# Two cross-attention and FFN layers: two normalisations moved to ScalarE, the one-hot table in its own transfer, orders, PSUM homes and zero matmuls rearranged

## The diff under test

The first two layernorms are normalised on ScalarE (`Identity` with scale rstd and bias -mean * rstd); VectorE negates the mean, and GpSimd multiplies it by rstd after its power. The one-hot table, 32 partitions x 224, has a transfer and a semaphore of its own ahead of the other constants. The order of every engine's pieces, the homes and the zero matmuls are replaced; SyncE loads the side weights first, both halves of x ahead of the attention weights, as the lists show. The counts of `FILL` add up to 17 before and 32 after.

```diff
-FILL = {("sa", 0): 7, ("x0", 0): 1, ("t0", 0): 2, ("q0", 1): 2, ("w0", 1): 2, ("x2", 1): 1, ("r1", 1): 1, ("sr", 0): 1}
+NORMALISED_ON_ACT = {(0, 0), (0, 1), (1, 0), (1, 1)}
+FILL = {
+    ("sa", 0): 5, ("bl", 0): 6, ("x0", 0): 1, ("q0", 1): 3, ("s0", 0): 1, ("m0", 1): 2, ("ka1", 0): 2,
+    ("g1", 0): 1, ("m1", 0): 1, ("s1", 0): 1, ("m1", 1): 4, ("w1", 0): 1, ("o1", 0): 3, ("r1", 1): 1,
+}
...
     "sp": """
-        lx/0 lc/0 ls/0 lk0/0 lq0/0 lx/1 le/0 bl/0 lk1/0 bm/0 lv0/0 bt/0 lr/0 lb/0 lp/0 lf/0 lv1/0 tf/0 tg/0 tu/0
-        tw/0 tx/0 ya/0 yb/0 ya/1 yb/1
+        ls/0 lc/0 lx/0 lx/1 lq0/0 lk0/0 le/0 bl/0 lv0/0 bm/0 lv1/0 bt/0 lr/0 lk1/0 lb/0 lf/0 lp/0 tu/0 tf/0 tg/0
+        tw/0 tx/0 ya/0 yb/0 ya/1 yb/1
...
     "act": """
-        x0/0 bl/0 q0/0 x0/1 es/0 k0/0 q0/1 t0/0 z0a/0 z0b/0 et/0 w0/0 t0/1 d0/0 v0/0 we0/0 we1/0 we2/0 z0b/1
-        z0a/1 w0/1 we3/0 x1/0 d0/1 v0/1 sf0/0 g/0 sf1/0 e0/0 x1/1 h/0 e1/0 g/1 sf2/0 sf3/0 e0/1 sp/0 e1/1 h/1
+        k0/0 n0b/0 x0/0 n0b/1 bl/0 q0/0 x0/1 es/0 q0/1 t0/0 z0b/0 z0a/0 et/0 w0/0 d0/0 v0/0 t0/1 we0/0 we1/0
+        we2/0 we3/0 z0a/1 z0b/1 n1b/0 x1/0 w0/1 sf0/0 d0/1 sf1/0 sf2/0 g/0 v0/1 e0/0 sf3/0 sp/0 e1/0 n1b/1 h/0
...
     "dve": """
-        n0a/0 k0/0 sa/0 n0b/0 n0a/1 ka0/0 n0b/1 q0/0 bl/0 m0/0 q0/1 ka1/0 m0/1 a0/0 va0/0 d0/0 g0/0 f0/0 r0/0
-        we0/0 we1/0 o0/0 n1a/0 n1b/0 d0/1 x1/0 r0/1 g/0 o0/1 n1a/1 n1b/1 we2/0 x1/1 we3/0 g/1 b/0 e2/0 sf/0 sp/0
+        k0/0 sa/0 n0a/0 n0a/1 bl/0 ka0/0 q0/0 m0/0 q0/1 va0/0 m0/1 d0/0 a0/0 g0/0 r0/0 f0/0 o0/0 n1a/0 we0/0
+        we1/0 we2/0 ka1/0 x1/0 d0/1 va1/0 g/0 r0/1 we3/0 o0/1 n1a/1 sf/0 x1/1 g/1 sp/0 b/0 e2/0 e3/0 n2a/0 b/1
...
     "pe": """
-        sa/0 bl/0 x0/0 ka0/0 q0/0 x0/1 m0/0 q0/1 t0/0 s0/0 z0/0 ka1/0 m0/1 w0/0 va0/0 t0/1 d0/0 g0/0 v0/0 f0/0
-        r0/0 s0/1 z0/1 o0/0 w0/1 d0/1 x1/0 v0/1 r0/1 g/0 ea0/0 o0/1 eb1/0 eb0/0 ea1/0 x1/1 h/0 eb2/0 eb0/1 b/0
+        sa/0 bl/0 x0/0 ka0/0 q0/0 x0/1 m0/0 q0/1 t0/0 s0/0 z0/0 va0/0 m0/1 w0/0 v0/0 d0/0 g0/0 r0/0 f0/0 t0/1
+        o0/0 s0/1 z0/1 va1/0 ka1/0 w0/1 x1/0 v0/1 d0/1 eb0/0 g/0 r0/1 ea0/0 ea1/0 o0/1 eb1/0 h/0 ea3/0 ea2/0
...
-                    pool.tensor_tensor(rstd[n][:, tiles(c)], ve[n][:, tiles(c)], neghalf[:, tiles(c)],
-                                       ALU.pow).then_inc(ln_rstd[n], 1)
+                    ins = pool.tensor_tensor(rstd[n][:, tiles(c)], ve[n][:, tiles(c)], neghalf[:, tiles(c)], ALU.pow)
+                    if (n, c) in NORMALISED_ON_ACT:
+                        chain.link(ins)
+                        ins = pool.tensor_tensor(shift[n][:, tiles(c)], mv[n][:, tiles(c), 0], rstd[n][:, tiles(c)], ALU.mult)
+                    ins.then_inc(ln_rstd[n], 1)
...
             act.dma_start(rel_s[:], rel).then_inc(ld_rel, 16)
-            act.dma_start(con_s[:], con).then_inc(ld_con, 16)
+            act.dma_start(onehot[:], con[0:NB, 0:NL]).then_inc(ld_oh, 16)
+            act.dma_start(con_s[:], con[:, NL:CW]).then_inc(ld_con, 16)
...
+            def normalised(n):
+                def piece(c):
+                    act.wait_ge(ln_rstd[n], c + 1)
+                    for i in range(first_tile(c), first_tile(c) + I):
+                        act.activation(xn[n][:, i], xs[n][:, i], ACT.Identity, scale=rstd[n][:, i:i + 1],
+                                       bias=shift[n][:, i:i + 1]).then_inc(xn_ready[n][c], 1)
+                return piece
...
                     ts = tiles(c)
+                    if (n, c) in NORMALISED_ON_ACT:
+                        chain.did(dve.tensor_scalar(mv[n][:, ts, 0], mv[n][:, ts, 0], -1.0, None, ALU.mult))
                     dve.tensor_scalar(ve[n][:, ts], mv[n][:, ts, 1], EPS, None, ALU.add).then_inc(ln_var[n], 1)
...
             def bias_lines(c):
                 free("bl", c)
-                pe.wait_ge(ld_con, 16)
+                pe.wait_ge(ld_oh, 16)
                 pe.wait_ge(ld_rel, 16)
```

More of the change, by code:

```diff
@@ L60, in constants @@
     rows = np.arange(P)
+    oh = np.zeros((P, NL))
+    oh[bucket(S - 1 - np.arange(NL)), np.arange(NL)] = 1
+    c["onehot"] = oh
     c["ident"] = np.eye(P)
@@ L68, in constants @@
     c["dsum"] = ones.reshape(P, -1)
-    oh = np.zeros((P, NL))
-    oh[bucket(S - 1 - np.arange(NL)), np.arange(NL)] = 1
-    c["onehot"] = oh
     c["first"] = np.tile(np.arange(E, 0, -1)[None, :], (P, 1))
@@ L92 @@
 for _text in """
[L93 to L97, removed]
+    bl 1 | ea0 5 4 | eb0 6 2 | ea1 1 5 | eb1 6 4 | c3 1 3 | c1 7 5 | c0 5 1 | c2 0 4 | pb 5 4 | pa 2 3 | x0 6 6
+    q0 7 7 | t0 0 1 | s0 2135 6451 | w0 7 4 | d0 6 1 | v0 2 3 | x1 6 5 | h 3 4 | x2 2 4 | q1 6 4 | t1 7 1
+    s1 5301 4536 | w1 7 4 | d1 0 1 | v1 2 3 | x3 1 3 | l 7 4 | sa 4 | ka0 3 | m0 1625 5460 | g0 6 | va0 0 | f0 7
+    r0 0 4 | o0 02 30 | ka1 3 | va1 0 | g 2 5 | b 0 6 | ea2 1 2 | eb2 6 5 | ea3 7 1 | eb3 2 4 | g1 3 | m1 2051 3564
+    f1 6 | r1 1 4 | o1 02 42 | sr 6
 """.replace("\n", "|").split("|"):
@@ L113 @@
     "pool": """
-        n0a/0 n0a/1 kb0/0 n1a/0 n1a/1 e0/0 kb1/0 e1/0 e0/1 e1/1 n2b/0 n2a/0 n2a/1 ub/0 n2b/1 n3a/0 n3a/1 c2/0
-        c0/0 c1/0 c3/0 c0/1 c2/1 c1/1 yb/0 ya/0
+        n0a/0 n0a/1 kb0/0 n1a/0 kb1/0 e0/0 n1a/1 e1/0 e0/1 e1/1 n2a/0 n2b/0 n2b/1 n2a/1 ub/0 n3a/0 n3a/1 c3/0
+        c0/0 c2/0 c1/0 c1/1 c0/1 c2/1 ya/0 yb/0
     """,
     "act": """
-        x0/0 bl/0 q0/0 x0/1 es/0 k0/0 q0/1 t0/0 z0a/0 z0b/0 et/0 w0/0 t0/1 d0/0 v0/0 we0/0 we1/0 we2/0 z0b/1
-        z0a/1 w0/1 we3/0 x1/0 d0/1 v0/1 sf0/0 g/0 sf1/0 e0/0 x1/1 h/0 e1/0 g/1 sf2/0 sf3/0 e0/1 sp/0 e1/1 h/1
@@ L120 @@
-        tg/0 tf/0 tx/0 x2/0 tw/0 q1/0 x2/1 q1/1 t1/0 z1a/0 z1b/0 t1/1 z1a/1 z1b/1 v1/0 w1/0 w1/1 d1/0 d1/1 v1/1
-        x3/0 l/0 x3/1 c2/0 c0/0 l/1 c1/0 c3/0 c0/1 c2/1 c1/1 c3/1
+        k0/0 n0b/0 x0/0 n0b/1 bl/0 q0/0 x0/1 es/0 q0/1 t0/0 z0b/0 z0a/0 et/0 w0/0 d0/0 v0/0 t0/1 we0/0 we1/0
+        we2/0 we3/0 z0a/1 z0b/1 n1b/0 x1/0 w0/1 sf0/0 d0/1 sf1/0 sf2/0 g/0 v0/1 e0/0 sf3/0 sp/0 e1/0 n1b/1 h/0
+        x1/1 tg/0 g/1 e0/1 tx/0 e1/1 h/1 tf/0 tw/0 x2/0 q1/0 x2/1 t1/0 q1/1 z1a/0 z1b/0 w1/0 t1/1 d1/0 v1/0
@@ L122 @@
+        z1a/1 z1b/1 w1/1 d1/1 v1/1 x3/0 l/0 c3/0 x3/1 c0/0 l/1 c2/0 c1/0 c1/1 c0/1 c2/1 c3/1
     """,
     "dve": """
-        n0a/0 k0/0 sa/0 n0b/0 n0a/1 ka0/0 n0b/1 q0/0 bl/0 m0/0 q0/1 ka1/0 m0/1 a0/0 va0/0 d0/0 g0/0 f0/0 r0/0
-        we0/0 we1/0 o0/0 n1a/0 n1b/0 d0/1 x1/0 r0/1 g/0 o0/1 n1a/1 n1b/1 we2/0 x1/1 we3/0 g/1 b/0 e2/0 sf/0 sp/0
-        e3/0 n2a/0 b/1 e2/1 a1/0 n2b/0 e3/1 n2a/1 n2b/1 g1/0 m1/0 va1/0 m1/1 f1/0 tf/0 tg/0 tx/0 tw/0 d1/0 d1/1
-        r1/0 r1/1 o1/0 n3a/0 o1/1 n3b/0 n3a/1 x3/0 n3b/1 l/0 x3/1 sr/0 c2/0 l/1 c0/0 c1/0 c3/0 c0/1 c2/1 c1/1
@@ L128 @@
-        c3/1 yb/0 ya/0 ya/1 yb/1
+        k0/0 sa/0 n0a/0 n0a/1 bl/0 ka0/0 q0/0 m0/0 q0/1 va0/0 m0/1 d0/0 a0/0 g0/0 r0/0 f0/0 o0/0 n1a/0 we0/0
+        we1/0 we2/0 ka1/0 x1/0 d0/1 va1/0 g/0 r0/1 we3/0 o0/1 n1a/1 sf/0 x1/1 g/1 sp/0 b/0 e2/0 e3/0 n2a/0 b/1
+        e2/1 n2b/0 a1/0 e3/1 n2a/1 g1/0 n2b/1 m1/0 f1/0 tf/0 m1/1 d1/0 tx/0 tw/0 r1/0 tg/0 o1/0 n3a/0 d1/1 n3b/0
+        r1/1 x3/0 o1/1 l/0 n3a/1 n3b/1 sr/0 x3/1 l/1 c3/0 c0/0 c2/0 c1/0 c1/1 c0/1 c2/1 c3/1 ya/0 yb/0 ya/1 yb/1
     """,
     "pe": """
-        sa/0 bl/0 x0/0 ka0/0 q0/0 x0/1 m0/0 q0/1 t0/0 s0/0 z0/0 ka1/0 m0/1 w0/0 va0/0 t0/1 d0/0 g0/0 v0/0 f0/0
@@ L132 @@
-        r0/0 s0/1 z0/1 o0/0 w0/1 d0/1 x1/0 v0/1 r0/1 g/0 ea0/0 o0/1 eb1/0 eb0/0 ea1/0 x1/1 h/0 eb2/0 eb0/1 b/0
-        g/1 ea0/1 ea2/0 ea1/1 ea3/0 eb1/1 eb3/0 h/1 ea2/1 b/1 eb2/1 ea3/1 eb3/1 x2/0 q1/0 g1/0 x2/1 m1/0 q1/1
-        va1/0 t1/0 m1/1 s1/0 z1/0 f1/0 t1/1 s1/1 z1/1 v1/0 w1/0 w1/1 d1/0 v1/1 d1/1 r1/0 r1/1 o1/0 o1/1 x3/0
-        sr/0 l/0 x3/1 c2/0 c0/0 l/1 c1/0 c3/0 c0/1 c2/1 c1/1 c3/1 pa/0 pb/0 yb/0 pa/1 ya/0 ya/1 pb/1 yb/1
+        sa/0 bl/0 x0/0 ka0/0 q0/0 x0/1 m0/0 q0/1 t0/0 s0/0 z0/0 va0/0 m0/1 w0/0 v0/0 d0/0 g0/0 r0/0 f0/0 t0/1
@@ L136 @@
+        o0/0 s0/1 z0/1 va1/0 ka1/0 w0/1 x1/0 v0/1 d0/1 eb0/0 g/0 r0/1 ea0/0 ea1/0 o0/1 eb1/0 h/0 ea3/0 ea2/0
+        x1/1 eb2/0 b/0 g/1 ea0/1 eb0/1 ea1/1 eb1/1 eb3/0 h/1 eb2/1 b/1 ea2/1 ea3/1 eb3/1 x2/0 q1/0 g1/0 m1/0
+        x2/1 f1/0 q1/1 t1/0 s1/0 z1/0 m1/1 w1/0 v1/0 d1/0 t1/1 s1/1 z1/1 r1/0 o1/0 w1/1 v1/1 d1/1 r1/1 x3/0 o1/1
+        l/0 sr/0 c3/0 c0/0 x3/1 c2/0 l/1 c1/0 c1/1 c0/1 c2/1 c3/1 pa/0 ya/0 pb/0 yb/0 pa/1 ya/1 pb/1 yb/1
     """,
@@ L221, in xattn_ffn @@
         bank = [es.enter_context(nc.psum_tensor(f"ps{n}", [P, 512], F32)) for n in range(NBANKS)]
-        con_s = sb("con_s", [P, CW])
-        c_s = {k: con_s[:, at:at + n] for k, (at, n) in CONSTS.items()}
+        con_s, onehot = sb("con_s", [P, CW - NL]), sb("onehot", [NB, NL])
+        c_s = {k: con_s[:, at - NL:at - NL + n] for k, (at, n) in CONSTS.items() if k != "onehot"}
         ident = c_s["ident"]
@@ L249, in xattn_ffn @@
         st6, mv = [sb(f"st{n}", [P, TT, 6]) for n in range(4)], [sb(f"mv{n}", [P, TT, 2]) for n in range(4)]
-        ve, rstd = [sb(f"ve{n}", [P, TT]) for n in range(4)], [sb(f"rstd{n}", [P, TT]) for n in range(4)]
```

(18 more changed lines are left out.)

## The computation

```python
x = x + xattn0(layernorm(x), ctx)   # 16 heads, scores = q k + rel_bias[bucket(s - t)], softmax, @ wo
x = x + moe(layernorm(x))           # router picks 1 of 8 experts: gate * (x @ expert_w[idx] + expert_b[idx])
x = x + xattn1(layernorm(x), ctx)   # 16 heads, with biases, no relative bias
x = x + ffn(layernorm(x))           # ternary weights: relu(h) ** 2, plus a low-rank side path

def _layernorm(x, axis=-1, eps=1e-05):
    m = jnp.mean(x, axis=axis, keepdims=True)
    v = jnp.var(x, axis=axis, keepdims=True)
    return (x - m) / jnp.sqrt(v + eps)
```

## The kernel as it stood

| | before |
|---|---|
| time, median of 3 runs (range) | 128.64 us (128.02 to 129.31) |
| the profiled execution: its own time | 128.82 us |
| its span on the slowest core, core 2 | 127.0 us |
| spans of the 8 cores | 121.7 to 127.0 us |
| mean granted TensorE clock of the cores | 0.929 to 0.970 |
| TensorE busy (matmuls) | 104.8 us, 83% |
| VectorE busy | 78.8 us, 62% |
| ScalarE busy | 65.6 us, 52% |
| GpSimd busy | 41.0 us, 32% |
| chain that ended last, by engine | PE 54%, DVE 13%, DMA 11%, ACT 9% |

### Profiler output for the unedited kernel

One profiled execution on the slowest core, in us unless ns is written; L12 is line 12 of the kernel. 1 busy time (PEld: TensorE's weight loads), 2 busy tenths in 40 slices (PEclk: granted clock), 3 DMA queues, 4 the chain that ended last, 5 costly groups with the idle time before them and its releaser, 6 DMA issues.

```text
span 127.0 us, 2256 instructions; the slowest of 8 cores (121.7 to 127.0 us)
## 1 busy us (share of the span) xinstructions
PE 104.8 (83%) x791; PEld 68.2 (54%) x795; DVE 78.8 (62%) x203; ACT 65.6 (52%) x147; POOL 41.0 (32%) x63
## 2 busy tenths in 40 slices
PE   5459967549999968999999977858997947999990
PEld 2059754423576536554444435636555736888770
DVE  0434584027592647767898896749934876358972
ACT  4002185901590678354799956355666013999600
POOL 8802100000000020159747902000696030588350
PEclk9999999855999999999999999995599999999999
DMA  3999415999991000000000000000089400000004
GB/s 91 220 358 304 139 7 152 136 262 258 363 350 48 0 0 0 0 0 8 0 0 0 0 0 3 3 5 0 16 167 154 81 0 0 5 0 0 0 0 165
DMA packets 9070, 10.46 MB, mean 82 GB/s; under 512 B 6428, under 2 KB 7364, under 8 KB 8676
## 3 DMA queue, kind: packets, MB, share of 16 engines
q1 hardware_dynamic: 8868, 10.09, 30.8%
q10 hardware_dynamic: 192, 0.24, 0.5%
HBM read 8.47 MB, written 0.55 MB: 71 GB/s over the span
## 4 chain that ended last, share of the span: by engine, by line
PE 54%; DVE 13%; DMA 11%; ACT 9%; issue 6%; POOL 2%; SPq 2%; DVEq 0%; POOLq 0%
PE ps L1061 25%; DMA bmax<-bias_lines 6%; DMA vfb_s<-vfb 4%; PE ps L1202 4%; PE ps L1232 3%; PE ps L1245 3%; PE ps L1118 3%; PE ps L1196 2%; ACT prob L689 2%; DVE st L892 2%; DVE mx L862 2%; DVE x L889 2%; PE ps L1312 2%; DVE rl L1018 2%; PE ps L1164 2%
## 5 line engine op out<-in xcount | busy, mean ns | idle before, releaser
L459 POOL TENSOR_TENSOR rstd<-ve,neghalf 128x2 f32<-128x2 f32 x8 | 5.6, 696 | 54.4 <-DVE ve L832 54.4
L862 DVE TENSOR_REDUCE mx<-ps 128x8 bf16<-128x512 f32 x16 | 9.9, 682 | 5.1 <-PE ps L1153 2.8
L584 ACT ACTIVATE prob<-ps 128x512 f32<-128x512 f32 x16 | 8.3, 602 | 7.9 <-PE ps L1215 7.9
L1061 PE MATMUL ps<-ewh,xh 128*128 128x512 f16 x32 | 12.1, 379 | 0.0
L1061 PE MATMUL ps<-ewh,xl 128*128 128x512 f16 x32 | 12.1, 379 | 0.0
L1061 PE MATMUL ps<-ewl,xh 128*128 128x512 f16 x32 | 12.1, 379 | 0.0
L522 POOL TENSOR_TENSOR ew_s<-prob 128x512 f32<-128x512 f32 x7 | 8.4, 1211 | 5.7 <-ACT prob L689 5.6
L1018 DVE TENSOR_TENSOR rl<-ew_s,rh 128x512 f16<-128x512 f32 x8 | 7.8, 1000 | 3.5 <-POOL ew_s L522 3.4
L1118 PE MATMUL ps<-con_s,xn 128*128 128x128 f32 x32 | 5.6, 299 | 2.9 <-DVE xn L839 2.9
L1367 PE MATMUL ps<-xh,tfc 128*128 128x256 f16 x32 | 7.9, 273 | 0.0
L1368 PE MATMUL ps<-xl,tfc 128*128 128x256 f16 x32 | 7.9, 273 | 0.0
(11 more groups left out here) (185 smaller groups left out, 256.0 us busy)
## 6 DMA issues: line engine op xcount, KB each, us to landing
ew_s<-ew SPq DMA_DIRECT2D x1, 2048.0 KB, 11.3
wvo_s<-wvo SPq DMA_DIRECT2D x2, 512.0 KB, 12.6
wp_s<-wp SPq DMA_DIRECT2D x1, 1024.0 KB, 11.8
wfc_s<-wfc SPq DMA_DIRECT2D x1, 1024.0 KB, 13.6
bst<-bias_lines SPq DMA_DIRECT2D x2, 320.0 KB, 10.6
x<-x SPq DMA_DIRECT2D x2, 256.0 KB, 4.3
wkq_s<-wkq SPq DMA_DIRECT2D x1, 512.0 KB, 5.4
out<-x SPq DMA_DIRECT2D x4, 128.0 KB, 1.8
```

What stands on the lines that cost most here:

```text
L584: act.activation(prob[l][:].rearrange("p (m r) t -> p m r t", m=KT)[:, :, r, cols(c)], psum(f"s{l}", c, r)[:].rearrange("p (m t) -> p m t" ...
L862: dve.tensor_reduce(dst, src, X, ALU.max).then_inc(emptied(f"m{l}", c, r)[0], 1)
L1061: last = pe.matmul(dst, lhsT, rhs, start=n == 0, stop=n == len(terms) - 1)
```

## Measured

Faster: a run takes 2.5% less time than it did.

The kernel takes 125.12 us (median of 4 runs, 124.7 to 125.65) where the kernel before took 128.33 us beside it (127.63 to 129.31): a ratio of 0.9747, with a 95% interval of 0.9695 to 0.9798, 3.2 us less. The forecast was 122.5 us, with a range of 119.3 to 127.0: the direction was right, the size nearly double. Some executions fall in a slower state, so the times and ratios told here are those of the faster executions of each kernel alone.

The account below looks back on a forecast made before the run. The prediction took a DRAM round trip of the bias lines to bound the kernel around the change; -5.1 - 1.9 - 1.0 + 0.9 + 1.0 = -6.1 gave 122.5 us, between 119.3 and 127.0.

Parts of the forecast that it names:

- the bias' round trip: Ahead of the second max product: bias lines written at 16.54 us, stored at 19.5, tile landing at 27.3, TensorE idling meanwhile.
- The product starts 5.1 us earlier: Second max product: VectorE's line copy at about 11.5 us, load again 7.43 us; everything up to the experts moves 5.1 us.
- 1.9 us for the clock of the stretch from 27.4 to 36 us: Stretch behind the product's start, at clock 0.78: shorter idling keeps the clock up, gaining 22% of 8.60 us, 1.9 us.
- 1.0 us from the zero matmuls for the stretch from 84 us: 14.00 us from 84: added zero matmuls may save some of the 24% lost, up to 3.4 us; 1.0 counted.
- 0.9 us against it for the longer normalisation: Ahead of the experts: ScalarE's normalisation adds a second GpSimd operation of about 0.70 us and a negation, costing 0.9 us.
- 1.0 us against it for 15 more zero matmuls: TensorE: fifteen more zero matmuls at 532 ns are 8 us, mostly falling into waits; a cost of 1.0 us counted.
- The way to slower: Scores: second bias tile behind 512 KB of weights holds them, zeros and normalisation on the path; about 131 us, slower 0.09.

## Review

### Why the prediction was right in direction and nearly twice too large

**What the outcome rests on.** The kernel became 3.2 us faster, 2.5%, through both halves of the change. The larger part is the second half, the orders, PSUM homes and zero matmuls from the third normalisation's transposes on: the new first half with the old second half took 127.53 us, 0.8% less than before, and the new second half adds 1.7% on it. Most of that is TensorE's clock. Behind 20 us every core of before had at least one stretch at half clock, and five of eight had one in the second half; in the profiled execution of after no core has one from 17 us to its last 3 us. With only the 12 zero matmuls of the second layer taken out again, six of eight cores fell to half clock in the second half, and the kernel took 126.73 us in place of 125.12. So 1.6 us by the medians, 1.1% by the ratios, hang on them; the two intervals overlap by 0.001, but of 32 cores in four executions 21 have a mean granted clock of at least 0.999 with these zeros, and 1 without.

The smaller part is the first half, where the product with the first bias tile no longer waits for it: seven of eight cores of before waited 1.3 to 2.8 us, none of after does. With nothing but VectorE's copy of the bias lines moved forward, the kernel of before took 125.83 us, 1.9% less. The whole new first half gives only 0.8%, less than this one move: it begins its first chunk later.

From the last product of the experts' bias to the end, cores of before took 54.8 to 54.9 us where the clock held and 55.9 to 56.4 where it fell; after, seven of eight took 54.0 to 54.1.

**Step by step.**

- *The kernel is bound by the bias' round trip, as TensorE idles for the tile until 27.4 us.* Right for the core that was read, and for the slow cores. Left out was the fastest core of the same profile: its product started at 22.2 us with no wait, so the wait was a matter of single cores.
- *The product starts 5.1 us earlier, and everything to the experts moves with it.* This is the step that failed. (16.54 less 11.5 is 5.0; the prediction wrote 5.1.) The tile did come that much earlier: on core 2 it landed by 22.1 us in place of 27.3. That was luck of two misses. VectorE's copy came at 13.7 us there, not 11.5 (12.6 for 15.7 in the median core), as ScalarE's copy stands behind two normalisations and a copy of x; and the load took 4.8 us, not 7.43 again. But the product started only 1.2 us earlier in the median core, 2.0 on core 2. With the tile there, the work of the first chunk holds it: on all eight cores of after the product starts 6.5 us behind VectorE's first maxima, and so it does on six of eight cores of the old kernel with the lines moved. These first maxima start at 17.2 to 19.0 us in after, and at 14.6 to 17.3 before, 1.4 us later in the median. So the wait's going is worth 2.6 us at the product, as the old kernel with the lines moved shows, and the new first half takes 1.4 of it back. About 0.6 of these are the normalisations on ScalarE: with them back on VectorE the product starts 0.6 us earlier. The rest was not split. Another bank for the product moved it by 0.2 us. Nor does the old kernel with lines and second half moved, 124.40 us, show the rest of the new first half to bring anything.
- *1.9 us for the clock of the stretch from 27.4 to 36 us.* The clock did rise, from 0.78 to 1.00. In the old kernel with the lines moved, the way from the product to the last bias product took 43.1 to 43.8 us on cores with a fall of the clock behind the product and 42.3 to 42.4 without; before took 43.7 in the median core and 43.2 on core 2, so the fall cost 1.4 us in the median and 0.9 on core 2. After shows 43.2 with the clock up: its orders put about 0.9 us more work in that stretch, which the sum did not have. Among it are the second layer's keys and values. No run took the zeros of the first layer away, so that these are what holds the clock there is not shown. Nor does it always hold: two kernels with this same first layer, the one without the second layer's zeros and the one with another bank for the product, fell behind the product on two cores of eight each, and took 44.5 to 44.9 us there.
- *1.0 us from the zero matmuls for the stretch from 84 us.* From the last bias product to the end it was 2.0 in the median core, 1.3 to 1.6 of it the clock. The other 0.7 is the 1.6 us that the orders bring (54.8 us to 53.2 without the zeros) less 0.9 for the zeros. Of the 1.6, 0.66 are only moved: the second layer's product of values now stands ahead of this stretch. The prediction had no term for the orders.
- *0.9 us against it for the longer normalisation.* In part found: 0.6 us at the product with the bias tile, as said. In the time it is not shown: with the first two normalisations back on VectorE the kernel took 125.48 us, within the noise of 125.12, and the experts' last bias product came at 67.6 us in both. Three of its cores lost their clock on the way there; the other five came at 67.2 in the median.
- *1.0 us against it for 15 more zero matmuls.* The 12 of the second layer cost 0.9 us on a core whose clock holds without them (53.2 us to 54.1), which is near it; the cost of those of the first layer was not measured.
- *The way to slower: the second bias tile holds the scores as long as before.* It holds them in neither kernel. No core waits for it; on core 2 it landed by 33.6 us before and 28.3 after, and its product starts at 36.0 and 35.5.

So the wait and the clock were the mechanisms, as named. The sum failed on its largest term, which took the shift of a transfer for that of the chain and put nothing for the first chunk's own delay of 1.4 us. Of its 6.1 us it had all ahead of the experts' end and nothing behind it (1.0 gained, 1.0 lost); in the median core 1.7 us came ahead of their last bias product and 2.0 behind it. That the total lies in the forecast range is owed in part to this second miss.

On the clock the Trainium skill says, in "TensorE: Matmul & The Clock Gate", section "HAM oscillation — how this bites in real kernels", that TensorE is throttled again during waits and starts the next piece of work cold. The traces agree on the seven cores of before that waited for the tile: their mean clock from 24 to 28 us is 0.51 to 0.66, and on core 2 TensorE was busy for 1.89 of the 5.40 us from 22.0 to 27.4. But the core that did not wait fell too, to 0.79 from 20 to 28 us, with TensorE busy for 6.90 of these 8 us.

### What to carry to other kernels

Read the same mark on all cores before pricing a wait: the core that does not wait shows what stands next, and the most that the wait can give is the difference to it, not the shift of the transfer; then ask whether the change moves what stands next. Products of zeros in the waits of TensorE cost 0.9 us on a core that kept its clock without them and saved 0.6 to 3.6 on the others, and the slowest core is the one that is timed. With engines that run in fixed orders, look at what stands first in the order: the transfers that the first product waits for, moved back by three places, cost 1.8%.

### What the hardware showed beside it

Early in the kernel TensorE ran at half rate under a recorded clock of 1.00. On core 1 of after, whose stretches 0 to 10 and 10 to 17 us show a granted clock of 1.00, these two rows of the timeline are the same eight products, for either chunk:

```profile
13.10 3.73 PE L1079 MATMUL ps<-xT,wq_s 128*128 128x256 f32 x8
...
19.41 1.89 PE L1079 MATMUL ps<-xT,wq_s 128*128 128x256 f32 x8
```

Single zero matmuls took 0.61 us at 9.0 us, and 0.38 at 21.6. The Trainium skill gives, in "TensorE: Matmul & The Clock Gate", section "Single matmul latency", a formula for either clock level; the estimate from it for 512 columns is 609 ns at 1.2 GHz and 379 ns at 2.4 GHz, which are these two durations. So the recorded clock of the first stretch can't be trusted, and the durations can. The core of before that was read for the prediction took 2.73 us for the same eight, between the two: when the rate rises differs from core to core. In the median core the eight took 3.5 us before and 3.7 after, a small part of why the first maxima of after come late. What sets it was not tried.

GpSimd's small power took 1.59 us instead of 0.70 while VectorE ran a long operation with two inputs from SBUF, core 2 of after:

```profile
35.86 3.67 DVE L829 SCALAR_TENSOR_TENSOR ewl<-ew_s,sc,ewh 128x1024 f16<-128x1024 f32 x3
36.10 1.59 POOL L462 TENSOR_TENSOR rstd<-ve,neghalf 128x2 f32<-128x2 f32 x1 [20.73 <-DVE ve L850]
37.77 0.62 POOL L465 TENSOR_TENSOR shift<-mv,rstd 128x2 f32<-128x2 f32 x1
```

The Trainium skill, "GPSIMD Engine Reference", section "1. Specifications", has GpSimd share its SBUF interfaces with VectorE, with contention against VectorE's operations of two SBUF inputs; the trace agrees, at more than double the time.
